# The last block of a recommender tower: order of the layers, layer 1 by planes, relus on two engines

### Which function is being tuned?

```python
e = jnp.stack([tbl_0[ids[:, 0]], ..., tbl_31[ids[:, 31]]], axis=1)   # (2048, 32, 128)
dot = jnp.einsum('bnd,bmd->bnm', e, e)
z = dot[:, iu, ju]                                                  # upper triangle, 496
h = jnp.concatenate([z, dense_ctx], axis=1)                         # (2048, 512)
h = jnp.maximum(h @ W_top1 + b_top1, 0.0)                           # 512 -> 512
h = jnp.maximum(h @ W_top2 + b_top2, 0.0)                           # 512 -> 256
y = h @ W_top3                                                      # 256 -> 1
```

### What does the change do?

In the last block, the second chunk of layer 2 and layer 3 of the block before move behind the last dots. The relus of the first half of the last block are done by VectorE. The second half has four accumulators of its own for layer 1, in the banks of `looked` and `trans`, and two for layer 2, in `dots`; its layer 1 runs plane by plane, each plane waiting for its own four slabs. Its relus are shared by ScalarE and VectorE, its layer 2 goes chunk of layer 1 by chunk of layer 1, and layer 3 of the first half stands behind its first plane. ScalarE issues its slabs for the second half with no relu of the last block ahead. The semaphores that are declared anew (`last_loaded`, `last1_out`, `last2_out`, `relu_dve`, `relu_last`) and the argument that gives each plane its own semaphore are left out below.

```diff
@@ -153,6 +153,10 @@
         hidden = [pb(f"hidden{n}", [P, H1]) for n in range(2)]
         looked = [pb(f"looked{n}", [P, 2, BS]) for n in range(BANKS)]
         y_ps = hidden[0][:, BS:BS + BLOCK_TILES]
+
+        last_y_ps = hidden[1][:, BS:BS + 1]
+        last1 = [looked[0][:, 0, 0:P], looked[1][:, 0, 0:P], looked[2][:, 0, 0:P], trans[:, 0, :]]
+        last2 = [dots[:, at:at + P // FEATS, :].rearrange("p t m -> p (t m)") for at in (0, QT // 2)]
 
         ids_loaded = sem("ids_loaded")
         lookup_ids_loaded = sem("lookup_ids_loaded")
@@ -240,16 +249,16 @@
                     if k > 1:
 
                         sp.wait_ge(layer_out, (C1 + C2) * (k - 2) + C1)
-                    load_slabs(sp, k - 1, 0, 2, range(0, SLABS, 2), pairs_loaded[0])
+                    load_slabs(sp, k - 1, 0, 2, range(0, SLABS, 2), PLANES * [pairs_loaded])
                 if k < LAST:
                     load_rows(k + 1)
                 store_dots(sp, k, 0, range(QUADS))
             sp.wait_ge(dots_stored, (half_no(LAST, 0) + 1) * QUADS * DMA)
             sp.wait_ge(layer_out, (C1 + C2) * (LAST - 1) + C1)
-            load_slabs(sp, LAST, 0, 1, range(SLABS), pairs_loaded[0])
+            load_slabs(sp, LAST, 0, 1, range(SLABS), PLANES * [pairs_loaded])
             store_dots(sp, LAST, 1, (0, 1))
             sp.wait_ge(dots_stored, BLOCKS * BLOCK_TILES * QUADS * DMA)
-            load_slabs(sp, LAST, 1, 1, range(0, SLABS, 2), pairs_loaded[1])
+            load_slabs(sp, LAST, 1, 1, range(0, SLABS, 2), last_loaded)
 
             sp.wait_ge(y_moved, BLOCKS + 2)
             sp.dma_start(out.rearrange("(p t) o -> p (t o)", t=TILES), y_sb[:]).then_inc(stored, DMA)
@@ -346,6 +355,9 @@
             def move_results(n, y, dst):
                 dve.wait_ge(y_out, n + 1)
                 nc.vector.tensor_copy(dst, y).then_inc(y_moved, 1)
+
+            def relu(ps, dst, bias, done=relu_dve):
+                nc.vector.tensor_scalar(dst, ps, bias, 0.0, ALU.add, ALU.max).then_inc(done, 1)
 
             dve.sem_inc(y_moved)
             dve.wait_ge(first_rows_loaded, DMA)
@@ -385,13 +397,24 @@
                 if k < LAST:
                     make_onehots(k + 1, 1, slice(1, None))
                     make_onehots(k + 1, 2, slice(0, 1))
-                move_results(k - 1, y_ps, y_sb[:, 2 * (k - 1):2 * k])
-                if k < LAST:
+                    move_results(k - 1, y_ps, y_sb[:, 2 * (k - 1):2 * k])
                     make_onehots(k + 1, 2, slice(1, None))
                     make_onehots(k + 1, EARLY, slice(0, 1))
                 move_dots(k, 1)
-            for h in range(2):
-                move_results(LAST + h, y_ps[:, h:h + 1], y_sb[:, 2 * LAST + h:2 * LAST + h + 1])
+            move_results(LAST - 1, y_ps, y_sb[:, 2 * (LAST - 1):2 * LAST])
+            for c in range(C1):
+                dve.wait_ge(layer_out, (C1 + C2) * LAST + (c + 1))
+                relu(hidden[c % 2][:, HALVES[0]], h1T[:, c, HALVES[0]], b1_sb[:, c:c + 1], relu_done)
+            for c in range(C2):
+                dve.wait_ge(layer_out, (C1 + C2) * LAST + (C1 + c + 1))
+                relu(hidden[c][:, HALVES[0]], h2T[:, c, HALVES[0]], b2_sb[:, c:c + 1])
+            move_results(LAST, y_ps[:, 0:1], y_sb[:, 2 * LAST:2 * LAST + 1])
+            for c in range(1, C1, 2):
+                dve.wait_ge(last1_out, c + 1)
+                relu(last1[c], h1T[:, c, HALVES[1]], b1_sb[:, c:c + 1])
+            dve.wait_ge(last2_out, 2)
+            relu(last2[1], h2T[:, 1, HALVES[1]], b2_sb[:, 1:2])
+            move_results(LAST + 1, last_y_ps, y_sb[:, 2 * LAST + 1:2 * LAST + 2])
 
         @block.scalar
         def _(act):
@@ -502,20 +525,19 @@
                     move_turned(k + 1, 0, 0)
                     move_looked(k + 1, 2, 0)
             relu(LAST - 1, 4)
-            move_turned(LAST, 1, 2)
-            relu(LAST - 1, 5)
-            move_turned(LAST, 1, 3)
-            move_turned(LAST, 1, 4)
+            for g in range(2, GROUPS):
+                move_turned(LAST, 1, g)
             move_dots(LAST, 1)
             store_dots(act, LAST, 1, (2, 3))
-            for u in range(C1):
-                relu(LAST, u, HALVES[0])
+            relu(LAST - 1, 5)
             act.wait_ge(dots_stored, BLOCKS * BLOCK_TILES * QUADS * DMA)
-            load_slabs(act, LAST, 1, 1, range(1, SLABS, 2), pairs_loaded[1])
-            for u in range(C1, C1 + C2):
-                relu(LAST, u, HALVES[0])
-            for u in range(C1 + C2):
-                relu(LAST + 1, u, HALVES[1])
+            load_slabs(act, LAST, 1, 1, range(1, SLABS, 2), last_loaded)
+            for c in range(0, C1, 2):
+                act.wait_ge(last1_out, c + 1)
+                nc.scalar.activation(h1T[:, c, HALVES[1]], last1[c], ACT.Relu, bias=b1_sb[:, c:c + 1]
+                                     ).then_inc(relu_last, 1)
+            act.wait_ge(last2_out, 1)
+            nc.scalar.activation(h2T[:, 0, HALVES[1]], last2[0], ACT.Relu, bias=b2_sb[:, 0:1]).then_inc(relu_last, 1)
 
         @block.tensor
         def _(pe):
@@ -660,26 +682,45 @@
             dot(LAST, 0, 3)
             layer2(LAST - 1, 0)
             turn(LAST, 1, 2)
-            layer2(LAST - 1, 1)
             turn(LAST, 1, 3)
-            layer3(LAST - 1, range(2))
             turn(LAST, 1, 4)
             for part in range(PARTS):
                 dot(LAST, 1, part)
-            pe.wait_ge(pairs_loaded[0], SLABS * DMA * BLOCKS)
+            layer2(LAST - 1, 1)
+            layer3(LAST - 1, range(2))
+            pe.wait_ge(pairs_loaded, SLABS * DMA * BLOCKS)
             pe.wait_ge(y_moved, BLOCKS)
             for c in range(C1):
                 layer1(LAST, c, HALVES[0])
             for c in range(C2):
                 layer2(LAST, c, HALVES[0])
-            layer3(LAST, (0,))
-            pe.wait_ge(pairs_loaded[1], SLABS * DMA)
-            pe.wait_ge(y_moved, BLOCKS + 1)
-            for c in range(C1):
-                layer1(LAST + 1, c, HALVES[1])
+
+            for r in range(PLANES):
+                pe.wait_ge(last_loaded[r], 4 * DMA)
+                for c in range(C1):
+                    inst = nc.tensor.matmul(last1[c], w1_sb[:, r, c * P:(c + 1) * P], pairs[:, r, HALVES[1]],
+                                            start=(r == 0), stop=(r == PLANES - 1))
+                    if r == PLANES - 1:
+                        inst.then_inc(last1_out, 1)
+                if r == 0:
+                    pe.wait_ge(relu_dve, C2)
+                    for c in range(C2):
+                        inst = nc.tensor.matmul(y_ps[:, 0:1], h2T[:, c, HALVES[0]], w3_sb[:, c:c + 1],
+                                                start=(c == 0), stop=(c == C2 - 1))
+                    inst.then_inc(y_out, 1)
+            for r in range(C1):
+                pe.wait_ge(relu_dve if r % 2 else relu_last, C2 + r // 2 + 1 if r % 2 else r // 2 + 1)
+                for c in range(C2):
+                    inst = nc.tensor.matmul(last2[c], w2_sb[:, r, c * P:(c + 1) * P], h1T[:, r, HALVES[1]],
+                                            start=(r == 0), stop=(r == C1 - 1))
+                    if r == C1 - 1:
+                        inst.then_inc(last2_out, 1)
+            pe.wait_ge(relu_last, C1 // 2 + 1)
+            pe.wait_ge(relu_dve, C2 + C1 // 2 + 1)
             for c in range(C2):
-                layer2(LAST + 1, c, HALVES[1])
-            layer3(LAST + 1, (1,))
+                inst = nc.tensor.matmul(last_y_ps, h2T[:, c, HALVES[1]], w3_sb[:, c:c + 1],
+                                        start=(c == 0), stop=(c == C2 - 1))
+            inst.then_inc(y_out, 1)
 
 
 def slab_rows():
```

More of the change, by code:

```diff
@@ L183, in build @@
         dots_stored = sem("dots_stored")
-        pairs_loaded = [sem(f"pairs_loaded{h}") for h in range(2)]
+        pairs_loaded = sem("pairs_loaded")
+        last_loaded = [sem(f"last_loaded{r}") for r in range(PLANES)]
+        last1_out = sem("last1_out")
+        last2_out = sem("last2_out")
+        relu_dve = sem("relu_dve")
+        relu_last = sem("relu_last")
         layer_out = sem("layer_out")
@@ L208, in load_slabs @@
                 queue.dma_start(pairs[rows:rows + 32, d // 4, h0 * P:(h0 + halves) * P].rearrange(
-                    "p (q t) -> p q t", t=QT), src).then_inc(loaded, DMA)
+                    "p (q t) -> p q t", t=QT), src).then_inc(loaded[d // 4], DMA)
         block = ctx.enter_context(nc.Block())
@@ L483, in _ @@
                             act.wait_ge(layer_out, (C1 + C2) * (k - 2) + C1)
-                        load_slabs(act, k - 1, 0, 2, range(1, SLABS, 2), pairs_loaded[0])
+                        load_slabs(act, k - 1, 0, 2, range(1, SLABS, 2), PLANES * [pairs_loaded])
                 relu(k - 1, 0)
@@ L623, in first_part @@
                     look_up(k, i)
-                pe.wait_ge(pairs_loaded[0], SLABS * DMA * k)
+                pe.wait_ge(pairs_loaded, SLABS * DMA * k)
                 pe.wait_ge(y_moved, k)
```

### What does the profiler show before the change?

The page is one execution under the profiler, slowest core; times in us unless marked ns, Lnnn a source line. Parts: engine busy times, 40 slices in busy tenths (PEclk is TensorE's granted clock), DMA queues, the critical chain, the costliest instruction groups (busy, mean ns, idle before and its releaser), DMA issues.

```text
span 449.9 us, 15248 instructions
## 1 busy us (share of the span) xinstructions
PE 402.4 (89%) x6544; PEld 368.0 (82%) x6544; DVE 276.7 (62%) x843; ACT 124.9 (28%) x259; POOL 311.4 (69%) x324
## 2 busy tenths in 40 slices
PE   0398779999999999999999999999999999899477
PEld 0397769888988899888988899888988899788466
DVE  3789488858288654958287744958287745910000
ACT  2235322232322331223322332223322333124011
POOL 4887877777777777777777777777777777775000
PEclk9998999999999999999999999999999999999687
DMA  7788742552335331633236231633246232623220
GB/s 199 215 224 223 248 112 57 125 146 63 95 100 103 120 99 52 146 121 86 70 98 119 98 100 52 146 122 97 54 106 137 79 99 53 147 55 95 44 54 1
DMA packets 53418, 49.07 MB, mean 109 GB/s; under 512 B 42796, under 2 KB 43116, under 8 KB 53256
## 3 DMA queue, kind: packets, MB, share of 16 engines
q1 hardware_dynamic: 25720, 24.48, 19.7%
q0 software_dynamic: 10240, 20.99, 18.2%
q10 hardware_dynamic: 17424, 3.17, 3.9%
HBM read 40.15 MB, written 8.58 MB: 108 GB/s over the span
## 4 chain that ended last, share of the span: by engine, by line
PE 61%; DVE 22%; DMA 8%; ACTq 3%; SPq 2%; ACT 2%; issue 1%
PE looked L534 25%; DVE onehot L335 16%; PE hidden L573 14%; PE dots L563 10%; PE trans L547 6%; PE hidden L580 5%; DMA place<-tbl 4%; ACTq L208 3%; DVE onehot L332 2%; SPq L208 2%; DVE low L307 2%; PE hidden L588 2%; DMA row_sb<-lookup_rows 2%; DVE dots_sb L343 1%; DMA first_rows_sb<-first_rows 1%
## 5 line engine op out<-in xcount | busy, mean ns | idle before, releaser
L271 POOL DMA_INDIRECT gathered<-tbl,rows_all x320 | 311.2, 973 | 101.7 <-issue 96.9
L534 PE MATMUL looked<-onehot,high 125*128 125x256 f32 x816 | 210.8, 296 | 28.8 <-DVE onehot L332 21.1
L335 DVE TENSOR_SCALAR_CACHE_REDUCE onehot<-row_sb 125x512 fp32r<-125x512 f16 (+1 forms) x364 | 219.0, 670 | 0.2
L534 PE MATMUL looked<-onehot,low 125*128 125x256 f32 x816 | 202.2, 286 | 0.0
L534 PEld LDWEIGHTS looked<-onehot,high 125*128 125x128 f32 x816 | 158.3, 194 | 36.5 <-DMA eye_sb<-eye 18.3
L534 PEld LDWEIGHTS looked<-onehot,low 125*128 125x128 f32 x816 | 158.7, 195 | 0.0
L419 ACT COPY embT<-looked 128x256 f32<-128x256 f32 x96 | 33.0, 393 | 138.6 <-PE looked L534 135.5
L573 PE MATMUL hidden<-pairs,place 128*128 128x256 f32 (+1 forms) x288 | 66.2, 383 | 1.4 <-DMA pairs<-spread 1.1
L411 ACT COPY embT<-trans 128x512 f32<-128x512 f32 x80 | 47.1, 588 | 67.8 <-PE trans L547 41.4
L563 PEld LDWEIGHTS dots<-embT 128*32 128x32 f32 x4096 | 47.0, 111 | 20.9 <-issue 14.2
L563 PE MATMUL dots<-embT 128*32 128x32 f32 x4096 | 55.3, 201 | 6.8 <-issue 5.7
(11 more groups left out here) (17 smaller groups left out, 70.8 us busy)
## 6 DMA issues: line engine op xcount, KB each, us to landing
spread<-dots_sb SPq DMA_DIRECT2D x62, 128.0 KB
row_sb<-lookup_rows SPq DMA_DIRECT2D x7, 768.0 KB, 4.7
gathered<-tbl,rows_all POOLq DMA_INDIRECT x320
place<-tbl SPq DMA_DIRECT2D x9, 448.0 KB
pairs<-spread SPq DMA_DIRECT2D x56, 32.0 KB
pairs<-spread ACTq DMA_DIRECT2D x56, 32.0 KB
place<-tbl SPq DMA_DIRECT2D x3, 560.0 KB
place<-w SPq DMA_DIRECT2D x1, 1024.0 KB
```

Source lines behind the costliest of these rows:

```text
L271: nc.gpsimd.indirect_dma_start(out=gathered[:, n % SLOTS, j, :], out_offset=None, in_=tables[f], in_offset=bass.IndirectOffsetOnAxis(ap=ro ...
L335: inst = nc.vector.tensor_scalar(ones, rows, float(c), None, ALU.is_equal, ALU.add, accum_out=marks[0:RP, mark:mark + 1])
L534: inst = nc.tensor.matmul(looked[i % BANKS][:, j - 2 * i, :], part[0:RP, cols], onehot[0:RP, place, j - 2 * i, :], start=(c == 0 and j == ...
```

### How long did it take before?

| | us |
|---|---|
| time, median of 3 runs (450.82 to 454.31) | 451.54 |
| time of the profiled execution | 453.4 |
| span of the profiled execution | 449.9 |
| TensorE busy (matmul) | 402.4 |
| VectorE busy | 276.7 |
| ScalarE busy | 124.9 |

### What happened to the run time?

Run time went down by 0.64%.

The changed kernel takes 449.61 us (median of 22 runs, 447.38 to 453.33) where the kernel before takes 452.51 us (22 runs, 450.74 to 457.18). The ratio is 0.9936, with a 95% interval of 0.9916 to 0.9955: 2.9 us faster. The profiled execution of the changed kernel took 450.94 us, with a span of 448.5 us.

A forecast was written before the change was run, and what follows sets the result against it. The prediction took the last block's tail, about 30 us with TensorE almost alone between transfers, as what counts: shortening shows fully, moving does not. A 0.6 us cost and the gains summed to 3.3 us less: 448.2 us, range 445.6 to 450.8.

The forecast's parts named there:

- A cost that was put at 0.6 us: Before layer 1 of the last block's first half: moved work ends near 426.6, after its slabs; costs about 0.6 us.
- a gain that was put too small: In the last layers: fewer idle gaps at a granted clock of 0.54 in the last layer 1; saves 0.5 us.
- The dots end about 1.5 us earlier.: Last block's dots: less work in front, ScalarE's copies still hold the turns; start 1.4 us earlier, end about 1.5 earlier.
- the two stops inside the dots: Inside the last dots: stops of 2.5 and 2.1 us on nothing but issue were expected to stay, moved but not filled.
- The work put behind them ends near 426.6, which costs about 0.6 us.: Behind the last dots: about 3 us of moved work ends just after the first half's slabs (426.04); costs about 0.6 us.
- Layer 1 of the last half starts 2.5 us earlier, as ScalarE's slabs no longer stand behind its relus.: Last half: layer 1 follows layer 2 directly at about 435, not 437.51; 2.5 us earlier, since slabs issue without intervening relus.
- about as forecast: Slabs of the last half: with ScalarE's issue no longer between two relus, they are there by about 433 to 434.
- 0.5 us for fewer idle gaps at a granted clock that was 0.54.: In the last layers: fewer idle gaps, where the granted clock was 0.54 in the last layer 1; saves 0.5 us.
- not 0.6: Layer 1 of the last half: layer 3 of the first half, now inside it, takes back 0.6 us.
- Relus hidden behind matmuls save 0.5 us, two engines 0.4.: Last half: layer 1's relus hidden behind matmuls save about 0.5 us before layer 2; sharing other relus saves about 0.4.
- The first term: Last half: relus of layer 1 hidden behind matmuls save about 0.5 us before layer 2.
- the second term: Last half: two engines in place of one on the other relus save about 0.4 us.

### Why the prediction came true, and where it erred inside

**The main cause.** The kernel became 2.9 us faster (ratio 0.9936, 0.9916 to 0.9955) because the last half of the last block no longer waits for ScalarE. Before, TensorE was idle for 2.23 us ahead of the last half, as ScalarE issued slabs before it did the relus of layer 2, and layer 1 of the last half then ran at half clock, in 6.76 us. Now VectorE does the relus of the first half, so that ScalarE issues its slabs without relus in between, and the last half has accumulators of its own and starts right behind layer 2. The gap is gone, and layer 1 of the last half took 4.02 us at a granted clock of 1.00. These two parts together, with nothing moved behind the dots, gave 0.9841 (0.9775 to 0.9908), 7.2 us. The third part, the move of a chunk of layer 2 and of layer 3 behind the last dots, gave some 4.4 us of that back (0.9936 over 0.9841 is 1.0097; by the width of the two intervals, an estimate, 1.2 to 7.5 us).

The prediction was 448.2 us, within 445.6 to 450.8, 3.3 us less than a median of 3 runs of the kernel before, 451.54 us; 22 runs gave 452.51 us. Direction and size came out, but the size by luck: the sum did not come about as it was laid out. A cost that was put at 0.6 us and was several times that, and a gain that was put too small, nearly cancelled.

**"The dots end about 1.5 us earlier."** This step failed. In the profiled executions they ended 0.6 us earlier (424.33 and 424.94), or 0.4 counted from the start of layer 2, and 0.1 beside the changed kernel with only the move undone (14.80 and 14.86 us after that start). The work taken away, 2.94 us, had filled waits between the turns: after it was gone TensorE waited there 0.77 us for ScalarE's copy and 1.29 us for the last gather, and the dots began 6.50 us after the start of layer 2 in place of 7.03. What the prediction did not name is the last gather, which holds the last turn whatever else stands in front. That the two stops inside the dots stay was right: 2.12 and 2.08 us.

**"The work put behind them ends near 426.6, which costs about 0.6 us."** This step failed most. It ended at 430.47, and layer 1 of the first half started at 430.77 in place of 426.04, 4.7 us later. The work was costed at the durations it had in front, 1.89 us and about 1 us. Behind the dots it took 3.78 and 1.87 us, for the granted clock was 0.50 there. It had fallen at 415.3, where it had fallen at 419.8 before: without the moved work TensorE was idle for longer between the turns. Put behind the dots, the work is on the path that ends last; in front of them it was not, as layer 1 of the first half waited for its slabs until 426.04 while the dots had ended at 424.94.

**"Layer 1 of the last half starts 2.5 us earlier, as ScalarE's slabs no longer stand behind its relus."** The mechanism is right and shown: with this part alone the kernel was 0.9916 (0.9880 to 0.9951) of before, and layer 1 of the last half started 2.7 us earlier (25.05 and 27.77 us after the start of layer 2). The start was not earlier in the changed kernel: 439.31 in place of 437.51, since the moved layers had pushed the whole first half back. With the move undone it was 22.9 us after the start of layer 2, in place of 27.8. The slabs of the last half were there by 435.0 in the changed kernel, about as forecast, but TensorE was not ready for them, so that the start at the first plane brought nothing there.

**"0.5 us for fewer idle gaps at a granted clock that was 0.54."** Too small. Layer 1 of the last half went from 6.76 to 4.02 us with layer 3 of the first half inside: 2.7 us. Layer 3 inside cost about 0.2 us of that, not 0.6, as the same layer 1 took 3.81 us at full clock in kernels without it inside. The kernel before was idle for 2.2 us ahead of it, from 434.3 to 436.5, and the granted clock fell to 0.50 at 436.9. The Trainium skill, page "TensorE: Matmul & The Clock Gate", section "What's actually happening", says that activity releases the throttle and names two states of the clock, 1.2 and 2.4 GHz; the trace agrees, with 0.50 behind the stops of the dots and behind the gap, 1.00 behind steady work. With eight useless products in the gap and nothing else changed, layer 1 took 3.81 us in the profiled execution and the start did not move. So there the clock is worth 2.95 us. How much it is worth in the typical execution was not settled: that kernel measured 0.9973 (0.9937 to 1.0010), which is not clear of no change.

**"Relus hidden behind matmuls save 0.5 us, two engines 0.4."** The first term came out, the second did not. Before, layer 2 of the last half began 0.46 us after layer 1; now it begins with no wait. From there to the last copy it took 3.31 us before (444.73 to 448.04) and 3.31 now (443.33 to 446.64), so the second term brought nothing that this shows.

The profiled tails add up: 4.7 us later start of the first half, 2.9 us less from there to the last half (11.47 to 8.54), 3.2 us less from its first product to layer 2 (7.22 to 4.02), nothing behind: 1.4 us earlier, the difference of the ends (448.04 and 446.64). The medians say 2.9; one execution of each kernel is not enough for more than the mechanism.

**What stays open.** The cost of the move came out at 0.2% alone (1.0019, 0.9979 to 1.0059), about 2.5 us beside the freed slab issue, about 4.4 us beside both. The intervals overlap, so that it differs with its company is not shown. In the profile with the move alone the clock was back before layer 1 of the first half (3.81 us), in the changed kernel not (6.20 us). Whether that is a property of the kernels or of the one execution that was profiled was not tried. Nor was it tried which part of the new last half brings its gain: the accumulators, the order by planes, the start at the first plane, or the shared relus.

### What carries over to other kernels?

Work that filled the waits of an engine was nearly free where it stood (0.5 us for 2.94) and cost its full time where it was put on the last path; before moving such work, look at what the engine does in the place that it leaves. What it leaves is idle time, and here the clock fell 4.5 us earlier for it. Cost moved work at the clock of the place it goes to: behind a stretch with gaps that was twice the time it took in front. And a queue that issues transfers for the next stage should not stand behind another stage's small operations: here 3.97 us of issue stood between two relus of 0.37 us each.

### What did the runs show of the hardware?

The move brought the fall of TensorE's clock forward. Counted from the start of layer 2 of the block in front, the granted clock fell to 0.50 after 5.3, 5.8 and 7.2 us in the three kernels that had a chunk of layer 2 and layer 3 behind the last dots, and after 9.6 to 11.8 us in the five that had them between the turns. These are one execution each.

The stops inside the dots move with the number of instructions in front. In the kernel before and the changed one the dots came in pieces of 105, 128 and 23, and of 121, 128 and 7 matmuls: 16 matmul records fewer ahead (8 of layer 2, 8 of layer 3), the borders 16 later, and between two stops 128 matmuls and 128 weight loads, 256 instructions, in all eight kernels. They ran through in 1.4 to 1.9 us, and the stops lasted 1.5 to 2.8 us. A transfer of the instruction queue lies near the start of each stop; in the kernel before, whose stops start at 417.86 and 422.31, from 417.5 to 418.0 and from 421.0 to 421.5:
```profile
q8 instruction: 1, 0.02, 15.3%
...
q8 instruction: 1, 0.02, 17.7%
```
The Trainium skill, page "Runtime: NRT & Kernel Launch", section "Instruction fetch mechanics", says that instructions are refilled in blocks of 16 KiB, 256 instructions, and that the cost of a border is mostly hidden. The trace agrees with the size of the block, and, if the stops are these borders, differs on the cost for instructions as short as these, with 1.5 to 2.8 us at each. No run here changed the instructions' number or size to prove the link.

The mean granted clock goes loosely with the time of an execution: over the 22 runs of the changed kernel the seven at 0.973 took 449.1 to 453.2 us and the four at 0.985 or more took 447.4 to 448.4, but the slowest, 453.3 us, had 0.977. The mean over all runs of a kernel was 0.977 and 0.978 in two sets of the kernel before, 0.979 for the changed one, and 0.984 for those with the slab issue freed alone, the last half alone, and both with the layers in front.
